# Bias of a graph network's two linear layers: from two TensorE products per half to one VectorE addition in PSUM each

## The edit

The split bias rows rs4 and bg4 with the eight small transfers that built them are gone. Two products in the first body make the two outer products once, and VectorE copies them into a tile rbias. In gh and gx the four-row bias product is left out, VectorE adds rbias to the bank in place, and ScalarE waits for that addition and not for the filled bank. A body has two halves with one gh and one gx each.

```diff
-        rs4 = sb("rs4", [4, 1, N], fp32r)
-        bg4 = sb("bg4", [4, 2, D], fp32r)
+        rbias = sb("rbias", [128, 2, 128])
...
+            def bias_products():
+
+                pe.wait_ge(setup_dve, SETUP_STEPS - 1)
+                mm(G[:, 0, 0:D], rs, bg[:, 0, :], start=True, stop=True).then_inc(setup_pe, 1)
+                mm(G[:, 1, 0:N], bg[:, 1, :], rs, start=True, stop=True).then_inc(setup_pe, 1)
...
                 if step == "gh":
                     pe.wait_ge(ready["gyT"], n + 1)
                     o = per_batch(fill(step, h, t))
-                    if isinstance(t, int) and t == 0:
-                        pe.wait_ge(rows_built, 16 * 4 * 2)
-                    mm(o, rs4[:, 0, :], bg4[:, 0:1, :].to_broadcast([4, BH, D]), start=True, stop=False,
-                       skip_group_check=True)
-                    for b in range(BH):
-                        i = mm(o[:, b, :], yT[:, h, b, :], wg0[:], start=False, stop=(b == BH - 1),
-                               skip_group_check=True)
+                    for b in range(BH):
+                        i = mm(o[:, b, :], yT[:, h, b, :], wg0[:], start=True, stop=True)
                     i.then_inc(full(step, h), 1)
...
                 if step == "gx":
                     pe.wait_ge(ready["gy2T"], n + 1)
                     o = per_batch(fill(step, h, t))
-                    mm(o, bg4[:, 1, :], rs4[:].to_broadcast([4, BH, N]), start=True, stop=False)
                     if isinstance(t, int) and t == 0:
                         pe.wait_ge(split_lo, 3)
                     for a, d in PASSES:
-                        i = mm(o, wg1[:, a, :], gah_parts(h)[d], start=False, stop=(a, d) == PASSES[-1])
+                        i = mm(o, wg1[:, a, :], gah_parts(h)[d], start=(a == d and a == HI),
+                               stop=(a, d) == PASSES[-1])
                     i.then_inc(full(step, h), 1)
...
             def take(step, h, t, dst, name, func=ACT.Copy, j=0):
 
-                wait_filled(act, step, h, t, j)
+                if step in ("gh", "gx"):
+                    act.wait_ge(ready[step + "_biased"], half_number(step, t, h) + 1)
+                else:
+                    wait_filled(act, step, h, t, j)
...
+                if step in ("gh", "gx"):
+                    wait_filled(dve, step, h, t)
+                    o = per_batch(bank_of(step, h))
+                    k = int(step == "gx")
+                    V.tensor_tensor(o, o, rbias[:, k:k + 1, :].to_broadcast([128, BH, 128]), ALU.add)\
+                        .then_inc(ready[step + "_biased"], 1)
                 if step == "gx":
                     part = xl[:, :, BH * h:BH * h + BH, :]
                     dve.wait_ge(ready["xl_hi"], n + 1)
...
                     if isinstance(t, int) and t == 0 and (step, h) == ("h2b", 1):
+                        dve.wait_ge(setup_pe, 6)
+                        chain(V.tensor_copy(rbias[:], G[:, 0:2, 0:128]))
                         split_weights(range(3, len(SPLITS)))
```

More of the change, by code:

```diff
@@ L264, in build_adj_resnorm_d4 @@
         loaded = sem("weights_loaded")
-        rows_built = sem("bias_rows_built")
         split_hi, split_lo = sem("weights_hi_ready"), sem("weights_lo_ready")
@@ L270, in build_adj_resnorm_d4 @@
                  "x1_kept", "gyT", "gh1", "gy2T", "xl", "x2", "x2T", "wh", "s1", "E", "L", "nmax", "P",
-                 "rsum", "PT", "x3", "agg", "stat", "hpre", "y2T_hi0", "y2T_hi1", "xl_hi", "gy2T_hi", "agg_hi"]
+                 "rsum", "PT", "x3", "agg", "stat", "hpre", "y2T_hi0", "y2T_hi1", "xl_hi", "gy2T_hi", "agg_hi", "gh_biased", "gx_biased"]
         ready = {n: sem(f"{n}_ready") for n in names}
@@ L320, in build_adj_resnorm_d4 @@
         bg = AGG[0:1, 4 + 2 * SKIPS, 0:2 * D].rearrange("p (l d) -> p l d", l=2)
-        rs_hl = AGG_r[0:1, 4 + 2 * SKIPS, 2 * D:4 * D].rearrange("p (k n) -> p k n", k=2)
-        bg_hl = AGG_r[0:1, 5 + 2 * SKIPS, :].rearrange("p (l k d) -> p l k d", l=2, k=2)
+        rs = AGG[0:1, 4 + 2 * SKIPS, 2 * D:3 * D]
         FIRST_LOADS = [(w1, l0_w1), (A_, adj), (I_, eye), (w_l2T, l2_wT), (a12, l2_a),
@@ L465, in _ @@
                 sp.dma_start(dst[:] if dst.__class__ is not bass.AP else dst, src).then_inc(loaded, 16)
[L467 to L472, removed]
             def body(t):
@@ L839, in body @@
                         setup_products()
+                    if isinstance(t, int) and t == 0 and (step, h) == ("h2b", 1):
+                        bias_products()
             bodies(pe, body)
@@ L898, in fused_step @@
                     for k, dst in enumerate((E[:, h], per_batch(AGG[:, n, :]))):
+                        count = fill_number((step, h, k), t)
+                        count = count if isinstance(count, int) else act.to_reg(count)
                         act.wait_ge(setup_dve, SETUP_STEPS)
-                        wait_filled(act, step, h, t, k)
+                        act.wait_ge(filled[BANK[(step, h, k)]], count)
                         act.activation(dst, per_batch(bank_of(step, h, k)), ACT.Copy).then_inc(ready["hpre"], 1)
@@ L1023, in _ @@
             chain(V.tensor_tensor(AHT[:], G[:, 3, 0:N], AHT[:], ALU.mult))
-            V.tensor_copy(rs_hl[:, HI, :], G[0:1, 0, 0:N])
-            V.tensor_copy(bg_hl[:, :, HI, :], bg[:])
+            V.tensor_copy(rs, G[0:1, 0, 0:N])
             V.tensor_copy(wa1[:], G[:, 1, 0:128])
             chain(V.tensor_copy(wa2[:], G[:, 2, 0:128]))
-            V.tensor_tensor(rs_hl[:, LO, :], G[0:1, 0, 0:N], rs_hl[:, HI, :].bitcast(fp32), ALU.subtract)
-            chain(V.tensor_tensor(bg_hl[:, :, LO, :], bg[:], bg_hl[:, :, HI, :].bitcast(fp32),
-                                  ALU.subtract))
             biases = [0]
```

## The program it belongs to

```python
def _L1_gnn_ref(x, adj, Wg0, bg0, Wg1, bg1, Wih, Whh, bih, bhh):
    h = jax.nn.relu(jnp.einsum('ts,bsh->bth', adj, x @ Wg0 + bg0))
    h = jax.nn.relu(jnp.einsum('ts,bsh->bth', adj, h @ Wg1 + bg1))
    ...  # LSTMs over windows of 1 to 4 rows of h
```

## Where the time went without the edit

| | |
|---|---|
| median of 3 runs | 1520.14 us (1518.06 to 1520.49) |
| the profiled execution | 1517.39 us, span 1515.4 us |
| mean granted TensorE clock | 0.983 |
| TensorE (PE) busy | 1440.2 us (95%) |
| VectorE (DVE) busy | 1081.1 us (71%) |
| ScalarE (ACT) busy | 947.1 us (62%) |
| GpSimd (POOL) busy | 285.9 us (19%) |
| chain that ended last | PE 86%, DVE 6%, ACT 5%, issue 2%, POOL 1% |

### Its profile

One profiled execution on the slowest core, in us unless ns is written; L12 is line 12 of the kernel. 1 busy time (PEld: TensorE's weight loads), 2 busy tenths in 40 slices (PEclk: granted clock), 3 DMA queues, 4 the chain that ended last, 5 costly groups with the idle time before them and its releaser, 6 DMA issues.

```text
span 1515.4 us, 27689 instructions
## 1 busy us (share of the span) xinstructions
PE 1440.2 (95%) x8696; PEld 1224.9 (81%) x8696; DVE 1081.1 (71%) x3473; ACT 947.1 (62%) x1980; POOL 285.9 (19%) x475
## 2 busy tenths in 40 slices
PE   8899999999999999999999999999999999767987
PEld 6797988888888979898888889798988888654455
DVE  4457676868677776767686777777676868675778
ACT  4556666565657565666666575656666665645868
POOL 0111211202121212111020212121211202110057
PEclk9999999999999999999999999999999999977999
DMA  3000000101010000001010100000000100054424
GB/s 107 15 14 1 18 26 1 43 0 42 0 42 0 35 7 28 14 7 35 0 42 0 42 0 35 7 28 14 21 21 0 42 0 28 1 182 136 155 98 152
DMA packets 29799, 54.28 MB, mean 36 GB/s; under 512 B 3386, under 2 KB 4676, under 8 KB 29636
## 3 DMA queue, kind: packets, MB, share of 16 engines
q1 hardware_dynamic: 29764, 53.84, 10.4%
HBM read 28.66 MB, written 25.17 MB: 36 GB/s over the span
## 4 chain that ended last, share of the span: by engine, by line
PE 86%; DVE 6%; ACT 5%; issue 2%; POOL 1%; DMA 0%; DVEq 0%; ACTq 0%; SPq 0%; POOLq 0%
PE G L774 29%; PE F L665 12%; PE F L676 7%; PE F L849 4%; PE F L653 4%; PE F L765 3%; PE F L696 2%; PE F L703 2%; PE F L645 2%; PE F L758 2%; PE F L736 2%; PE F L636 2%; PE F L680 2%; PE F L712 2%; PE F L752 2%
## 5 line engine op out<-in xcount | busy, mean ns | idle before, releaser
L916 ACT ACTIVATE G<-G,gbias 128x512 f32<-128x512 f32 (+2 forms) x448 | 239.8, 536 | 148.2 <-PE G L774 146.2
L774 PE MATMUL G<-XW,wih 128*128 128x256 f32 (+2 forms) x1584 | 294.0, 324 | 7.9 <-DVE XW L1204 5.5
L774 PEld LDWEIGHTS G<-XW,wih 128*128 128x128 f32 x1584 | 242.4, 190 | 28.5 <-DVE XW L1204 6.8
L567 POOL TENSOR_TENSOR XW<-H,XW 128x256 fp32r<-128x256 f32 (+1 forms) x112 | 99.2, 903 | 670.0 <-ACT XW L924 670.0
L774 PE MATMUL G<-hs,whh 128*128 128x256 f32 (+2 forms) x1152 | 205.4, 313 | 0.1
L665 PE MATMUL F<-y2T,w 128*128 128x512 f32 x768 | 190.8, 401 | 3.6 <-DVE y2T L1090 3.6
L774 PEld LDWEIGHTS G<-hs,whh 128*128 128x128 f32 x1152 | 172.2, 189 | 9.1 <-DVE hs L1214 0.3
L665 PEld LDWEIGHTS F<-y2T,w 128*128 128x128 f32 x768 | 142.9, 189 | 36.4 <-DVE wg L1044 2.6
L1181 DVE SCALAR_TENSOR_TENSOR gact<-G,gact 128x512 f32<-128x512 f32 (+2 forms) x96 | 47.4, 494 | 124.6 <-ACT gact L916 124.6
L929 ACT ACTIVATE tanhc<-cell 128x512 f32<-128x512 f32 (+2 forms) x176 | 90.1, 512 | 72.3 <-DVE cell L1187 63.6
L676 PEld LDWEIGHTS F<-w,h2T 128*128 128x128 f32 x1024 | 118.5, 192 | 8.4 <-DVE x L1160 4.3
(11 more groups left out here) (171 smaller groups left out, 2778.2 us busy)
## 6 DMA issues: line engine op xcount, KB each, us to landing
xin<-in_x SPq DMA_DIRECT2D x32, 256.0 KB, 2.6
x_dram<-x SPq DMA_DIRECT2D x32, 256.0 KB, 2.0
hpre_dram<-E SPq DMA_DIRECT2D x32, 256.0 KB, 2.0
X<-hpre_dram SPq DMA_DIRECT2D x8, 1024.0 KB, 10.1
X<-x_dram SPq DMA_DIRECT2D x8, 1024.0 KB, 5.5
out_rows<-fin SPq DMA_DIRECT2D x32, 256.0 KB, 2.0
AGG<-in_l_wihT SPq DMA_DIRECT2D x1, 1024.0 KB, 7.6
AGG<-in_l_whhT SPq DMA_DIRECT2D x1, 768.0 KB, 7.9
```

The costliest lines, as they stand in the source:

```text
L567: pool.tensor_tensor(dst[LO], src, dst[HI].bitcast(fp32), ALU.subtract).then_inc(xr_lo, 1)
L774: i = mm(o, weights[:, a, g * D:(g + 1) * D], data[d], start=first and (a, d) == PASSES[0], stop=last and (a, d) == PASSES[-1], skip_group ...
L916: act.activation(gact[:, 0:width] if g == GATE_G else G[:, g, 0:width], G[:, g, 0:width], ACT.Tanh, bias=gbias[:, p - 1, g:g + 1], scale=1 ...
```

## Forecast, written ahead of the run

TensorE was taken to bound the fused part; dropped products save 27.5 us, but waits at body ends outweigh them, a net loss of 1.7 us per body, times 16 is 27 us: 1547 us, range 1530 to 1559.

## On the chip

Run time went up by 2.0%.

The changed kernel takes 1549.82 us (median of 4 runs, 1549.02 to 1550.36) and the kernel before, in the same comparison, 1519.10 us: 30.7 us slower, ratio 1.0205 with a 95% interval of 1.0192 to 1.0218.

What follows compares the result with a forecast made beforehand.

Steps and rivals of the forecast that it cites:

- main reason: At the end of a body, a VectorE pass between product and ScalarE's copy loses 1.3 to 2 us net per body.
- The products give 1.7 us per body: TensorE drops four bias products of 0.43 us per body: 1.7 us, or 27.5 us over 16 bodies.
- A pass takes 0.69 us: Each VectorE addition over 512 columns of PSUM, between product and ScalarE's copy, takes 0.69 us.
- The addition for the first half's gh costs nothing, since other products lie between: In gh of the first half, the added VectorE pass costs nothing because other products lie between.
- gah of the second half starts at 701.7 and not at 701.0: At the body's end, VectorE is held until about 700.2, then 0.7 us adding and 0.6 us ScalarE: gah at 701.7.
- The next body's first gates start near 706.3, xl of the second half near 707.7: Additions in gx queue on VectorE: first gates near 706.3, not 705.08; ScalarE takes xl near 707.7, not 705.28.
- The next h1 product is 2 us late, and that sets the loss: Next body: h1 at 711.0, not 709.0, after ScalarE's late gate functions and yT copy; 1.7 us net loss taken.
- Setup changes by well under a microsecond: In the setup before the loop's steady bodies, the change shifts the time by well under a microsecond.

## Afterwards

### Why the prediction was right, and where it was off

The prediction was 1547 us (1530 to 1559) with 0.88 on slower; the measured 1549.8 us lies within. Its main reason holds, two of its steps failed, and one held for another reason than was given.

Below, gh, gah and gx are the second network's products in turn (weights 0, adj, weights 1), each done for two halves of a body; xl is the copy of gx that the LSTM's gate products read; ax and h1 are products of the first network in the next body. The seam is the end of one body and the start of the next. Times of the changed kernel are brought to the same body of the kernel before by taking off 16.46 us, the distance between the openings of the two bodies.

**The main cause.** At the end of a body each step waits for the one ahead of it: product, copy by ScalarE, next product. The change puts a VectorE pass of 0.69 us between product and copy, and VectorE comes to it only after what stands ahead in its order. With the additions left out the kernel took 1494.55 us, and with them 1549.8 us: they cost 55.3 us, 3.40 us per body, more than the 1.80 us per body that the missing products gave. With passes of the same length beside the chain, for which nobody waits, the kernel before rose by 6 us only (1518.5 to 1524.6 us). So it is the place in the chain, and not VectorE's load. Those passes read SBUF and the additions PSUM, but TensorE's products are as long beside the additions as without them (gah of the second half 1.15 us in both), so a conflict over PSUM doesn't show. And with the additions cut to 0.16 us each but left in the chain it took 1516.5 us: of the 3.40 us per body 2.06 come from cutting the length of the passes, and the other 1.34 are what remains of the short passes, the wait for VectorE's queue and one more handing over. By the traces with and without additions the one in gh of the first half costs TensorE 0.48 us, that in gh of the second half 1.05, that in gx of the first half 1.25, and 0.62 us follow behind.

**The products give 1.7 us per body.** Right: without products and without additions a body took 80.75 us, against 82.55 before, 1.80 us less.

**A pass takes 0.69 us.** Right: all 64 additions lie between 689 and 701 ns. The Trainium skill's page "VectorE: DVE Perf Modes", section "The TRN2 errata", gives (N + 151) / 0.96 ns for an fp32 tensor_tensor, 691 ns for 512 elements. The traces agree with 0.69 us. An estimate by that formula for 4 elements is 161 ns, nearly all of it the fixed part, and the short passes took 0.16 us.

**The addition for the first half's gh costs nothing, since other products lie between.** Right against the kernel before, but not for that reason. It delays the hidden state of LSTM slot 9, and the gate products that read it stand still for it. The profile has the wait inside the group of products, before and after the change:

```profile
693.65 1.21 PE L774 MATMUL G<-hs,whh 128*128 128x256 f32 x9
```

```profile
709.51 1.70 PE L765 MATMUL G<-hs,whh 128*128 128x256 f32 x9
```

That is 0.49 us, and TensorE had come there 0.60 us ahead, as gh's bias product is gone. Behind this point it was 0.11 us ahead of the body before, and would have kept the 0.60 us without the addition.

**gah of the second half starts at 701.7 and not at 701.0.** Right in kind, too large in size: it started at 717.80 - 16.46 = 701.34. VectorE was taken to be held until 700.2; it began the addition at 716.35 - 16.46 = 699.89.

**The next body's first gates start near 706.3, xl of the second half near 707.7.** Measured 722.40 - 16.46 = 705.94 and 723.51 - 16.46 = 707.05. The mechanism was right: each addition queues behind VectorE's low part, the last one also behind VectorE's pass of the step backT.

**The next h1 product is 2 us late, and that sets the loss.** This step failed. It was 1.00 us late (726.47 - 16.46 = 710.01 against 709.01). I had it wait for ScalarE's gate functions and copy of yT; TensorE came to it from the ax products (724.60 us, 1.95 us long) without waiting, as ScalarE's copy had ended by then (725.71 us, 0.61 us long). The rest of the loss came another way. VectorE's queue was 1.77 us behind after the last xl, and with it the layer norm's statistics (724.75 - 16.46 = 708.29, before 706.52) and the hidden state of the first slot, before and after the change:

```profile
710.60 0.69 DVE L1198 SCALAR_TENSOR_TENSOR H<-G,tanhc 128x512 f32<-128x512 f32 x1
```

```profile
728.83 0.69 DVE L1198 SCALAR_TENSOR_TENSOR H<-G,tanhc 128x512 f32<-128x512 f32 x1
```

The latter is 712.37 in the time of the body before. ScalarE copies that state before the gate functions of the second slot (713.43, before 711.84), and behind them x2T, and the third network's product wh, which reads x2T, began 1.57 us late. From there the shift stayed up to the next seam. So 1.60 us per body, near the 1.7 us taken, was the right sum by a partly wrong route: a delay set too large at h1 was made up by one that was not foreseen. That is luck.

**Setup changes by well under a microsecond.** This step failed too, by 2.9 us. The new products of the first body stood behind the last products of the step h2b, VectorE waited 4.14 us for them, and the split of the LSTM weights, which waits behind VectorE's copy of the bias tile, began at 35.27 us and not at 32.36 us. With the two products moved ahead of those of h2b, the kernel took 1545.0 us and not 1549.8; by the traces that gives back 2.4 us at the opening of the second body.

**The sum by the two traces.** The first addition of xin comes 2.9 us late, the sixteen seams add 26.5 us (27 predicted), and the last bodies 2.4 us: 31.8 us, which is the difference of the spans, 1547.2 and 1515.4 us. In the last bodies the granted clock falls twice in either kernel, and for longer after the change: it is 0.66 over 1320 to 1330 us and 0.62 over 1341 to 1350 us, against 0.79 over 1292 to 1300 us and 0.72 over 1309 to 1315 us for about the same work before. That the last 2.4 us come from the clock was read from the traces and not tried.

### What to carry to other kernels

Before work goes from the busiest engine to one with idle time, look at who waits there. Where product, copy and product hand over at once, four VectorE passes of 0.69 us cost 3.40 us per body and the four products of 0.43 us that they replaced 1.80 us, while four passes of that length with nobody waiting for them cost 0.33 us. Such a delay is carried on, by the order of the engine's queue, to work that has nothing to do with it: by the traces some 0.6 us of the 1.60 us per body came by way of VectorE's later statistics and hidden state in the next body. A setup product belongs early in its queue, since two tiny ones behind larger ones held up the weight split by 2.9 us.

### What the runs showed of the hardware that was not expected

After the same short wait of TensorE the granted clock fell in some bodies and not in others. In the kernel with VectorE adding in gh alone TensorE stood still ahead of gah of the second half for 1.39 us in thirteen of sixteen bodies, and for 1.75, 0.98 and 1.32 us in the first three. In three bodies the granted clock fell to half (1.2 GHz) within 2 us after TensorE had gone on: in one it was 1.00 up to 549.0 us, 0.54 over 549 to 554 us and 1.00 again from 556.5 us, against 1.00 in the same stretch of the next body. These bodies took 2.7 to 3.0 us more; two of them had the wait of 1.39 us and one that of 1.32 us. At the other thirteen seams it stayed at 2.4 GHz. The changed kernel has the same sixteen waits, to the hundredth, and at all of its seams the granted clock was 1.00 (22 to 34 us from the opening of each body). With VectorE adding in gx alone this wait is 0.33 us, and the clock was 1.00 at all seams too. So the wait does not settle the fall, and whether it is needed for one is not shown; what decides was not tried. This is why one run's total should be read beside the length of its bodies: for gh alone the total, 22.2 us over before, would have said more than half of the loss, and the undisturbed bodies say a quarter.
